# Feed-forward quantisation of an attention block: product and maximum in one VectorE operation, half of the gates quantised on GpSimd, later maxima spread by TensorE

## The chip, the cores and the metric

One core of a Trainium2 chip runs the whole kernel. The metric is the device time of one execution in microseconds (us), the median of several runs. The engines are called as in the profile: PE is TensorE, DVE is VectorE, ACT is ScalarE, POOL is GpSimd, SP issues DMAs.

## What is computed

A token contraction, one attention block with 16 heads and a gated feed-forward block over h of 8 batches x 640 tokens x 256. Only the feed-forward part (256 to 768 to 256) is touched by the change. Its reference, with the layer-normed h as x:

```python
def act_qdq(x):                       # one scale for the whole tensor
    qmax = 2.0 ** 15 - 1.0
    scale = jnp.maximum(jnp.max(jnp.abs(x)) / qmax, 1e-12)
    return jnp.clip(jnp.round(x / scale), -qmax - 1.0, qmax) * scale
x = act_qdq(x)
up = act_qdq(x @ lpbq_dequant(w_up).T)
gate = act_qdq(x @ lpbq_dequant(w_gate).T)
sig = fixed_qdq_u16(jax.nn.sigmoid(gate))
gate = act_qdq(gate * sig)
o = act_qdq(gate * up)
return o @ lpbq_dequant(w_down).T
```

Each act_qdq needs the largest absolute value of its whole tensor before the first element of it can be quantised. That cuts the work into stages.

## The kernel before

Everything up to the layer norm of the attention's result takes the first 1631 us and stays as it is. The code is written per engine, with semaphores between the engines; what an engine does, it does in the order of the code. After that come these stages:

- **Gate stage.** 48 units (UNITS), each one of 8 batches (b) and one of 6 blocks of 128 gate features (f), 128 partitions x 640 tokens. DVE quantises x batch by batch (`quantise_x`, L1445: xq to 16-bit integers, L1448; its high half as float16, L1451; its low half, L1453), one batch ahead. PE makes 12 matmuls per unit (L782) into a ring of three pairs of PSUM banks, ACT copies a unit to G (L997), DVE takes the largest absolute value of each partition (L1459).
- **First scale.** DVE joins the 48 maxima (`tensor_max`, L1421), POOL reduces them over the partitions (`all_max`, L448), and DVE makes the scale from it (`quant_scale`).
- **Gate/up stage.** PE makes the 48 up units. Per unit ACT copies the up unit to ubuf (L997), quantises the gate (gq, L1015) and takes its sigmoid (sg, L1017); POOL quantises the sigmoid (sq, L457); DVE multiplies gq by sq into G (L1483), takes the maximum of ubuf (L1485) and that of the product (L1487). SP stores ubuf to HBM (L363).
- **Second and third scale.** The same way by POOL (L448), two values.
- **Product stage.** 30 groups of 1024 columns, two at a time. SP loads u (L374), ACT quantises the product (tq, L1024) and u (uq, L1026), DVE multiplies them (L1503) and takes the maxima (L1507).
- **Fourth scale, then the down projection** (L1519 to L1530 on DVE, L796 on PE).

## Time and profile before

| what | us |
|---|---|
| median of 3 runs | 2011.01 (2010.57 to 2017.58) |
| the profiled execution | 2011.91 |
| its span, first to last instruction | 2010.1 |
| PE busy in the span | 1766.5 (88%) |
| DVE busy | 1481.5 (74%) |
| ACT busy | 1140.1 (57%) |
| POOL busy | 1015.0 (50%) |

The busy times are of the whole span, most of it attention. For a change in the last 380 us they say little, and the rows further down are taken stage by stage. An engine's busy time is the time in which it had at least one instruction; waiting instructions are not counted.

### The profile page before, as it was taken

Reading aid. Unit: us, or ns where it says so; the run is one execution under the profiler, and the core shown is the slowest. Engines: PE = TensorE matmul, PEld = TensorE weight load, DVE = VectorE, ACT = ScalarE, POOL = GpSimd, SP = SyncE. Lnnn points to the kernel's source line nnn. Section 1 sums busy time; section 2 is a strip of 40 time slices with the busy share of each in tenths; the row PEclk is TensorE's granted clock in tenths of the full one; section 3 lists DMA queues with packets and bytes.
Section 4 is the critical chain, followed back from the end, with each engine's and each line's share of the span. In section 5 each row is a group of like instructions: output and inputs, shape, how many; then the busy total and the mean of one; then the engine's idle time right before and its main releaser. Section 6 shows DMA issues by size and latency. Waiting matters only on the chain.

```text
span 2010.1 us, 39689 instructions
## 1 busy us (share of the span) xinstructions
PE 1766.5 (88%) x14812; PEld 1020.5 (51%) x14812; DVE 1481.5 (74%) x2009; ACT 1140.1 (57%) x1785; POOL 1015.0 (50%) x717
## 2 busy tenths in 40 slices
PE   6998899998999999899989989998999879782079
PEld 5775444554554455455545544554554357541068
DVE  5696666678677767866786787678678656698976
ACT  0454566565656655665666566566656524797900
POOL 0034667666666666666666667666666600231000
PEclk8999999999999999999999999999999989996579
DMA  7340001000100100010010001000100100234623
GB/s 285 126 160 27 27 14 34 15 15 14 45 17 15 40 17 18 15 41 15 20 30 24 15 19 43 14 15 17 44 15 14 47 14 0 92 150 153 221 94 125
DMA packets 68496, 105.85 MB, mean 53 GB/s; under 512 B 11248, under 2 KB 51824, under 8 KB 68336
## 3 DMA queue, kind: packets, MB, share of 16 engines
q1 hardware_dynamic: 56224, 85.43, 13.2%
q10 hardware_dynamic: 10704, 12.99, 1.8%
q0 software_dynamic: 1408, 5.24, 0.8%
q8 instruction: 106, 1.74, 0.3%
q14 instruction: 54, 0.44, 0.1%
HBM read 51.52 MB, written 31.46 MB: 41 GB/s over the span
## 4 chain that ended last, share of the span: by engine, by line
PE 56%; issue 13%; DVE 13%; ACT 10%; POOL 3%; SPq 2%; ACTq 1%; DMA 1%; DVEq 0%; POOLq 0%
PE ps L578 13%; PE ps L564 13%; PE ps L520 8%; PE ps L607 5%; ACT probs L864 4%; PE ps L796 4%; PE ps L598 4%; PE ps L476 3%; PE ps L541 3%; DVE nmax L1229 3%; POOL psum_p L442 3%; ACT gq L1015 2%; SPq L346 2%; PE ps L589 2%; DVE o_norm L1253 1%
## 5 line engine op out<-in xcount | busy, mean ns | idle before, releaser
L864 ACT ACTIVATE probs<-ps,sc 128x640 f32<-128x640 f32 x640 | 508.3, 794 | 528.6 <-PE ps L564 528.6
L442 POOL TENSOR_TENSOR psum_p<-psum_p,probs 128x640 f32<-128x640 f32 x384 | 593.3, 1545 | 255.5 <-ACT probs L864 241.4
L1229 DVE TENSOR_REDUCE nmax<-ps 128x2 f32<-128x640 f32 x640 | 522.1, 816 | 194.1 <-PE ps L541 186.2
L578 PE MATMUL ps<-probs,v_part 128*64 128x320 f32 x2560 | 415.4, 445 | 0.0
L442 POOL TENSOR_TENSOR psum_p<-probs 128x640 f32<-128x640 f32 x128 | 202.8, 1584 | 230.4 <-ACT probs L864 230.4
L578 PEld LDWEIGHTS ps<-probs,v_part 128*64 128x64 f32 x2560 | 155.3, 136 | 161.2 <-issue 75.8
L541 PE MATMUL ps<-KH,QH 64*128 64x320 f16 x1280 | 194.4, 300 | 45.8 <-DVE nmax L1229 45.0
L564 PE MATMUL ps<-QH,KL 64*128 64x320 f16 x1280 | 192.3, 297 | 0.0
L564 PE MATMUL ps<-QH,dk_hi 64*128 64x320 f16 x1024 | 158.9, 307 | 19.3 <-ACT probs L864 14.9
L564 PEld LDWEIGHTS ps<-QH,dk_hi 64*128 64x128 f16 x1024 | 49.7, 93 | 219.8 <-ACT probs L864 111.8
L564 PE MATMUL ps<-QL,dk_hi 64*128 64x320 f16 x1024 | 153.7, 296 | 0.0
L796 PE MATMUL ps<-down_hi,oh 128*128 128x256 f16 x240 | 66.7, 278 | 99.0 <-DVE ol L1523 99.0
L1240 DVE RECIPROCAL inv<-sums 128x320 f32<-128x320 f32 x64 | 137.1, 2143 | 8.9 <-ACT sums L914 8.9
L476 PE MATMUL ps<-w,xbuf 128*128 128x256 f32 x512 | 119.1, 391 | 20.6 <-ACT h_all L820 10.1
L1253 DVE TENSOR_TENSOR o_norm<-o_raw,inv_all 128x640 f32<-128x640 f32 x63 | 115.2, 1828 | 24.3 <-DMA inv_all<-inv 23.0
L598 PE MATMUL ps<-wv_hi,X 128*128 128x256 f16 x640 | 120.8, 273 | 0.2 <-DVE X L1205 0.2
L541 PEld LDWEIGHTS ps<-KH,QH 64*128 64x128 f16 x1280 | 63.0, 94 | 112.5 <-DVE nmax L1229 82.5
L476 PEld LDWEIGHTS ps<-w,xbuf 128*128 128x128 f32 x512 | 99.0, 197 | 35.3 <-issue 10.5
L448 POOL PARTITION_ALL_REDUCE sc<-sc x4 | 1.5, 367 | 194.7 <-DVE sc L1421 187.7
L1217 DVE SCALAR_TENSOR_TENSOR QL<-ps,b_scaled,QH 128x640 f16<-128x640 f32 x64 | 56.6, 884 | 55.2 <-ACT QH L871 55.2
L520 PE MATMUL ps<-X,wk_hi 128*128 128x320 f16 x512 | 92.9, 304 | 0.0
L520 PE MATMUL ps<-X,wq_hi 128*128 128x320 f16 x512 | 92.2, 303 | 0.0
(211 smaller groups left out, 3430.0 us busy)
## 6 DMA issues: line engine op xcount, KB each, us to landing
inv_all<-inv SPq DMA_DIRECT2D x504, 40.0 KB, 1.9
xbuf<-x_t SPq DMA_DIRECT2D x32, 512.0 KB, 3.5
u_scratch<-ubuf SPq DMA_DIRECT2D x48, 320.0 KB, 2.2
uin<-u_scratch SPq DMA_DIRECT2D x30, 512.0 KB, 3.4
h_scratch<-h_all POOLq DMA_DIRECT2D x8, 640.0 KB, 3.9
h<-h_scratch SPq DMA_DIRECT2D x8, 640.0 KB, 4.4
h_scratch<-h SPq DMA_DIRECT2D x8, 640.0 KB, 3.5
hin<-h_scratch SPq DMA_DIRECT2D x10, 512.0 KB, 4.9
```

The source lines that it names most:

```text
L442: pool.tensor_tensor(dst, src, probs[:, N % RING, :, :], ALU.add).then_inc(sum_done, 1)
L476: last = mm(ps[:, bank, 0:D], xbuf[i][:, k, d, :], w2[:, k, d, :], start=n == 0, stop=n == KT * DC - 1)
L520: last = mm(proj[:, half, 0:HT], lhs(wt, part), rhs(xp, part, half), start=n < 2, stop=n >= 10)
L541: last = mm(peak[:, h, :], QH[S % SETS][rows, t * 128:(t + 1) * 128], KH[S % SETS][rows, half * HT:(half + 1) * HT], start=True, stop=True)
L564: last = mm(score[:, h, :], lhs[rows, :], rhs[rows, :], start=j == 0 and n == 0, stop=n == len(passes) - 1, skip_group_check=j > 0)
L578: last = mm(av[64 * h:64 * h + 64, :], v_part[S // 2 % 2][:, j, c:c + 64], probs[:, N % RING, h, :], start=j == 0, stop=j == TT - 1)
L598: last = mm(small[:, (j % 2) * 256:(j % 2) * 256 + 256], X[:, at_x:at_x + 128], wt[:, k, c * 256:(c + 1) * 256], start=n == 0, stop=n == 5)
L796: last = mm(ps[:, 4 * k + j, 0:D], ot[k][:, f, j * 128:(j + 1) * 128], wt[:, f * D:(f + 1) * D], start=m == 0, stop=m == 3 * FT - 1)
L864: fn(probs[:, N % RING, :, :], score, ACT.Exp, scale=S_SCORE).then_inc(prob_ready, 1)
L1229: v.tensor_reduce(nmax[:, S % 2, 2 * t:2 * t + 2, half], peak, op=ALU.max, axis=AX.X, negate=True).then_inc(top_free, 1)
L1240: v.reciprocal(inv[:, :], sums[:, :]).then_inc(inverted, 1)
L1253: v.tensor_tensor(two(o_norm[:, :]), two(o_raw[S % 2][:, :]), inv_all[:, :, :], ALU.mult).then_inc(o_normed, 1)
```

## The change

- The product and its maximum become one operation, `tensor_tensor_reduce`. It stores minus the product and keeps the maximum of that and 0, so it finds the most negative product only. The most positive one belongs to the largest gate value, since both factors grow with the gate: DVE takes a maximum without absolute value of every gate unit (`gate_top`, 36 of them in the gate stage, 4 between reduction and scale, 8 in the gate/up stage), and that single value goes through the same quantisation (gq_top, sg_top, sq_top) and joins pmax as its 49th column. The multiplier of the products gets a minus sign.
- The quantised gates of odd units are made by POOL instead of ACT; gq is a ring of three.
- In the gate stage ACT makes xq and its high half for batches 1 to 7; DVE makes only the low half, after the fourth unit of the batch before.
- In the product stage groups go by three, with three buffers, and POOL quantises each third u.
- For the scales after the gate/up stage and after the product stage PE turns the column of maxima into a row, DVE takes its maximum, and a matmul with ones spreads it over the partitions.
- The loops of these stages are written out, except that of the product stage on ACT, DVE and SP.

```diff
@@ -119,7 +119,13 @@
-        pmax = place("pmax", [128, UNITS], F32)
+        pmax = place("pmax", [128, UNITS + 1], F32)
+        gpos = place("gpos", [128, UNITS], F32)
+        gtop = place("gtop", [128, 1], F32)
+        gq_top = place("gq_top", [128, 1], I16)
+        sg_top = place("sg_top", [128, 1], F32)
+        sq_top = place("sq_top", [128, 1], U16)
+        top_row = place("top_row", [1, 2], F32)
...
-        gq = [place(f"gq{i}", [128, T], I16, a) for i in range(2)]
+        gq = [place(f"gq{i}", [128, T], I16, a) for i in range(3)]
...
+        uin = [place(f"uin{i}", [128, GC], F32, a) for i in range(3)]
+        uq = [place(f"uq{i}", [128, GC], I16, a) for i in range(3)]
+        tq = [place(f"tq{i}", [128, GC], I16, a) for i in range(3)]
...
+            for k in range(3):
                 sp.dma_start(uin[k][:, :], u_dram[:, k * GC:(k + 1) * GC]).then_inc(u_loaded[k], 16)
...
-                    sp.wait_ge(uq_ready, 2 * (c - 1) + k + 1)
...
+            with sp.Fori(1, NG // 3) as c:
+                for k in range(3):
+                    sp.wait_ge(uq_ready[k], c)
+                    sp.dma_start(uin[k][:, :], u_dram[:, bass.ds(c * 3 * GC + k * GC, GC)]).then_inc(u_loaded[k], 16)
...
@@ -448,15 +456,35 @@
                 pool.partition_all_reduce(sc[:, 18 + 2 * k:18 + 2 * k + width], sc[:, 30:30 + width], 128, RMAX).then_inc(red_done, 1)
             all_max(0)
             all_max(1)
-            with pool.Fori(0, UNITS // 2) as c:
...
-                    pool.wait_ge(sg_ready, n + 1)
...
-                    pool.tensor_scalar(sq[k][:, :], sg[k][:, :], 65536.0, 1.0, ALU.mult, ALU.mult).then_inc(sq_ready, 1)
-            all_max(2)
...
+            unit_g = lambda n: G[:, n % FT, n // FT * T:n // FT * T + T]
+            def gate_quantised(n):
+                if n >= 3:
+                    pool.wait_ge(p_ready, n - 2)
+                pool.tensor_scalar(gq[n % 3][:, :], unit_g(n), S_GM, 1.0, ALU.mult, ALU.mult).then_inc(odd_gq_ready, 1)
+            def sigmoid_quantised(n):
+                pool.wait_ge(sg_ready, n + 1)
+                if n >= 2:
+                    pool.wait_ge(p_ready, n - 1)
+                pool.tensor_scalar(sq[n % 2][:, :], sg[n % 2][:, :], 65536.0, 1.0, ALU.mult, ALU.mult).then_inc(sq_ready, 1)
+            pool.wait_ge(scales_ready, 2)
+            for n in range(UNITS):
+                if n % 2 == 0:
+                    gate_quantised(n + 1)
+                sigmoid_quantised(n)
+                if n == 20:
+                    pool.wait_ge(gtop_ready, 1)
+                    pool.tensor_scalar(gq_top[:, :], gtop[:, :], S_GM, 1.0, ALU.mult, ALU.mult).then_inc(gq_top_ready, 1)
+                if n == 24:
+                    pool.wait_ge(sg_top_ready, 1)
+                    pool.tensor_scalar(sq_top[:, :], sg_top[:, :], 65536.0, 1.0, ALU.mult, ALU.mult).then_inc(sq_top_ready, 1)
+            pool.wait_ge(scales_ready, 3)
+            for c in range(NG // 3):
+                pool.wait_ge(u_loaded[2], 16 * (c + 1))
+                pool.wait_ge(t_ready, 3 * c + 3)
+                pool.tensor_scalar(uq[2][:, :], uin[2][:, :], S_UM, 1.0, ALU.mult, ALU.mult).then_inc(uq_ready[2], 1)
...
@@ -784,6 +812,18 @@
                                         m += 1
                         last.then_inc(unit_done, 1)
             pe.wait_ge(unit_copied, 3 + 2 * UNITS)
+            def spread_tops(k, n):
+                pe.wait_ge(red_ready, k + 1)
+                for i in range(n):
+                    last = nc.tensor.transpose(ps[0:1, 4 + k, i * 128:(i + 1) * 128], sc[:, 30 + i:31 + i], ident[:, :])
+                last.then_inc(tops_turned, 1)
+                pe.wait_ge(tops_reduced, k - 1)
+                mm(ps[:, 4 + k, 256:256 + n], ident[0:1, 0:1].to_broadcast([1, 128]), top_row[0:1, 0:n], start=True, stop=True).then_inc(tops_spread, 1)
+            spread_tops(2, 2)
+            spread_tops(3, 1)
...
@@ -998,32 +1038,45 @@
             act.wait_ge(h2_stored, 16 * B)
             act.sem_inc(unit_copied, 3)
-            with act.Fori(0, B) as b:
...
+            for n in range(UNITS):
+                b, f = divmod(n, FT)
+                if f == 1 and b + 1 < B:
+                    act.wait_ge(xl_ready, b + 1)
+                    fn(xq[:, :], X32[:, (b + 1) * (XB // 2):(b + 1) * (XB // 2) + KT * T], ACT.Copy, scale=S_XI).then_inc(xq_chain, 1)
+                if f == 2 and b + 1 < B:
+                    act.wait_ge(xq_chain, b + 2)
+                    fn(X[:, (b + 1) * XB:(b + 1) * XB + KT * T], xq[:, :], ACT.Copy).then_inc(xh_ready, 1)
+                copy_unit(n, f, G[:, f, b * T:(b + 1) * T])
             fn(warm[:, :], ones[:, 0:1], ACT.Sigmoid)
-            with act.Fori(0, B) as b:
...
-                    act.wait_ge(p_ready, n + 1)
-                    fn(gq[f % 2][:, :], G[:, f, bass.ds(b * T, T)], ACT.Copy, scale=S_GM).then_inc(gq_ready, 1)
...
+            act.wait_ge(scales_ready, 2)
+            for n in range(UNITS):
+                f = n % FT
+                if n >= 3:
+                    act.wait_ge(u_stored[f % 3], 16 * (n // 3))
+                    act.wait_ge(u_max, n - 2)
+                copy_unit(UNITS + n, f, ubuf[f % 3][:, :])
+                if n % 2 == 0:
+                    if n >= 3:
+                        act.wait_ge(p_ready, n - 2)
+                    fn(gq[n % 3][:, :], G[:, f, n // FT * T:n // FT * T + T], ACT.Copy, scale=S_GM).then_inc(gq_ready, 1)
+                    act.wait_ge(gq_ready, n // 2 + 1)
+                else:
+                    act.wait_ge(odd_gq_ready, n // 2 + 1)
+                if n >= 2:
+                    act.wait_ge(sq_ready, n - 1)
+                fn(sg[n % 2][:, :], gq[n % 3][:, :], ACT.Sigmoid, scale=S_G).then_inc(sg_ready, 1)
+                if n == 22:
+                    act.wait_ge(gq_top_ready, 1)
+                    fn(sg_top[:, :], gq_top[:, :], ACT.Sigmoid, scale=S_G).then_inc(sg_top_ready, 1)
             act.wait_ge(scales_ready, 3)
...
+            with act.Fori(0, NG // 3) as c:
+                for k in range(3):
+                    act.wait_ge(t_ready, 3 * c + k + 1)
+                    fn(tq[k][:, :], Gf[:, bass.ds(c * 3 * GC + k * GC, GC)], ACT.Copy, scale=S_TM).then_inc(tq_ready, 1)
+                    if k < 2:
+                        act.wait_ge(u_loaded[k], 16 * (c + 1))
+                        fn(uq[k][:, :], uin[k][:, :], ACT.Copy, scale=S_UM).then_inc(uq_ready[k], 1)
...
@@ -1415,24 +1468,30 @@
             scale_link = Ready(dve, scale_chain)
...
+            def tensor_max(k, parts, between=lambda: None):
                 for n, p in enumerate(parts):
                     ins = v.tensor_reduce(sc[:, 30 + n:31 + n], p, op=ALU.max, axis=AX.X)
                     if n < len(parts) - 1:
                         scale_link(ins, wait=False)
                 ins.then_inc(red_ready, 1)
+                between()
+                if k >= 2:
+                    m = len(parts)
+                    dve.wait_ge(tops_turned, k - 1)
+                    v.tensor_reduce(top_row[0:1, 0:m], ps[0:1, 4 + k, 0:128 * m].rearrange("p (m n) -> p m n", n=128), op=ALU.max, axis=AX.X).then_inc(tops_reduced, 1)
+                    dve.wait_ge(tops_spread, k - 1)
+                    return [ps[:, 4 + k, 256 + n:257 + n] for n in range(m)]
                 dve.wait_ge(red_done, k + 1)
                 return [sc[:, 18 + 2 * k + n:19 + 2 * k + n] for n in range(len(parts))]
...
+            def quant_scale(top, unit, scale, mult, sign=1.0):
                 scale_link(v.tensor_scalar(S_TMP, top, unit, 1.0 / QMAX16, ALU.mult, ALU.mult))
                 scale_link(v.tensor_scalar(scale, S_TMP, 1e-12, None, ALU.max))
                 scale_link(v.reciprocal(S_ALL, scale))
...
+                return v.tensor_scalar(mult, S_ALL, unit, sign, ALU.mult, ALU.mult)
...
@@ -1442,69 +1501,74 @@
             dve.wait_ge(scales_ready, 1)
             dve.wait_ge(last_x_ready, TT)
-            def quantise_x(b):
...
-                v.tensor_scalar(xq[:, :], X32[:, bass.ds(b * (XB // 2), KT * T)], S_XI, None, ALU.mult).then_inc(xq_chain, 1)
...
-                v.tensor_copy(part(0), xq[:, :]).then_inc(xh_ready, 1)
+            part = lambda b, hl: X[:, b * XB + hl * KT * T:b * XB + (hl + 1) * KT * T]
+            def low_of_x(b):
                 dve.wait_ge(xh_ready, b + 1)
...
+                v.tensor_tensor(part(b, 1), xq[:, :], part(b, 0), ALU.subtract).then_inc(xl_ready, 1)
+            unit_g = lambda n: G[:, n % FT, n // FT * T:n // FT * T + T]
+            def gate_max(n):
+                dve.wait_ge(unit_copied, 3 + n + 1)
+                v.tensor_reduce(gmax[:, n:n + 1], unit_g(n), op=ALU.max, axis=AX.X, apply_absolute_value=True).then_inc(g_max, 1)
+            def gate_top(n):
+                v.tensor_reduce(gpos[:, n:n + 1], unit_g(n), op=ALU.max, axis=AX.X).then_inc(g_pos, 1)
+            TOPS = 36
...
-            quantise_x(0)
...
-                quantise_x(b + 1)
...
+            v.tensor_scalar(xq[:, :], X32[:, 0:KT * T], S_XI, None, ALU.mult).then_inc(xq_chain, 1)
+            dve.wait_ge(xq_chain, 1)
+            v.tensor_copy(part(0, 0), xq[:, :]).then_inc(xh_ready, 1)
+            low_of_x(0)
+            for n in range(UNITS):
+                b, f = divmod(n, FT)
+                gate_max(n)
+                if n < TOPS:
+                    gate_top(n)
+                if f == 3 and b + 1 < B:
+                    low_of_x(b + 1)
             dve.wait_ge(g_max, UNITS)
...
+            top, = tensor_max(1, [gmax[:, :]], lambda: [gate_top(n) for n in range(TOPS, TOPS + 4)])
             scale_link(v.scalar_tensor_tensor(S_RED, pow2[:, 5:6], 1.0 / W_SCALE, S_X, ALU.mult, ALU.mult))
             quant_scale(top, S_RED, S_G, S_GM).then_inc(scales_ready, 1)
-            dve.sem_inc(p_ready, 2)
-            dve.sem_inc(u_max, 3)
...
-                    v.tensor_tensor(g, gq[f % 2][:, :], sq[f % 2][:, :], ALU.mult).then_inc(p_ready, 1)
...
-                    v.tensor_reduce(pmax[:, bass.ds(n, 1)], g, op=ALU.max, axis=AX.X, apply_absolute_value=True).then_inc(p_max, 1)
...
+            for n in range(UNITS):
+                dve.wait_ge(sq_ready, n + 1)
+                v.tensor_tensor_reduce(out=unit_g(n), in0=gq[n % 3][:, :], in1=sq[n % 2][:, :], scale=-1.0, scalar=0.0, op0=ALU.mult, op1=ALU.max,
+                                       accum_out=pmax[:, n:n + 1]).then_inc(p_ready, 1)
+                dve.wait_ge(unit_copied, 3 + UNITS + n + 1)
+                v.tensor_reduce(umax[:, n:n + 1], ubuf[n % 3][:, :], op=ALU.max, axis=AX.X, apply_absolute_value=True).then_inc(u_max, 1)
+                if TOPS + 4 + n < UNITS:
+                    gate_top(TOPS + 4 + n)
+                if n == 12:
+                    dve.wait_ge(g_pos, UNITS)
+                    v.tensor_reduce(gtop[:, :], gpos[:, :], op=ALU.max, axis=AX.X).then_inc(gtop_ready, 1)
+                if n == 30:
+                    dve.wait_ge(sq_top_ready, 1)
+                    v.tensor_tensor(pmax[:, UNITS:UNITS + 1], gq_top[:, :], sq_top[:, :], ALU.mult).then_inc(p_max, 1)
+            dve.wait_ge(p_max, 1)
+            dve.wait_ge(p_ready, UNITS)
+            dve.wait_ge(u_max, UNITS)
             u_top, p_top = tensor_max(2, [umax[:, :], pmax[:, :]])
             scale_link(v.scalar_tensor_tensor(S_RED, pow2[:, 4:5], 1.0 / W_SCALE, S_X, ALU.mult, ALU.mult))
             scale_link(quant_scale(u_top, S_RED, S_U, S_UM))
             scale_link(v.tensor_scalar(S_RED, S_G, 1.0 / 65536, None, ALU.mult))
...
-            dve.sem_inc(t_ready, 2)
...
+            quant_scale(p_top, S_RED, S_T, S_TM, -1.0).then_inc(scales_ready, 1)
+            dve.sem_inc(t_ready, 3)
+            with dve.Fori(0, NG // 3) as c:
+                for k in range(3):
+                    dve.wait_ge(tq_ready, 3 * c + k + 1)
+                    dve.wait_ge(uq_ready[k], c + 1)
+                    v.tensor_tensor(Gf[:, bass.ds(c * 3 * GC + k * GC, GC)], tq[k][:, :], uq[k][:, :], ALU.mult).then_inc(t_ready, 1)
+                for k in range(3):
+                    dve.wait_ge(t_ready, 3 * c + k + 4)
+                    v.tensor_reduce(omax[:, bass.ds(c * 3 + k, 1)], Gf[:, bass.ds(c * 3 * GC + k * GC, GC)], op=ALU.max, axis=AX.X, apply_absolute_value=True).then_inc(t_max, 1)
             dve.wait_ge(t_max, NG)
             top, = tensor_max(3, [omax[:, :]])
             scale_link(v.tensor_scalar(S_RED, S_T, S_U, None, ALU.mult))
```

Two places in the order of the instructions, first DVE in the gate/up stage, one unit. `G` is the product, `umax` and `pmax` are the maxima of u and of the product. Before (the loop's body, first unit):

```order
L1483 ISA [waits sq_ready,sg_ready]
L1483 TENSOR_TENSOR G<-gq_154,sq_158 128x640
L1484 REGISTER_ALU
L1485 ISA [waits unit_copied]
L1485 TENSOR_REDUCE umax<-ubuf_150 128x1
L1486 REGISTER_ALU
L1487 REGISTER_ALU [waits p_ready]
L1487 TENSOR_REDUCE pmax<-G 128x1
```

Of the change, units 0 and 1:

```order
L1541 ISA G,pmax<-gq_160,sq_165 128x640 [waits sq_ready]
L1541 ISA pmax 128x1
L1544 TENSOR_REDUCE umax<-ubuf_156 128x1 [waits unit_copied]
L1517 TENSOR_REDUCE gpos<-G 128x1
L1541 ISA G,pmax<-gq_161,sq_166 128x640 [waits sq_ready]
L1541 ISA pmax 128x1
```

Two passes over 640 columns of the product have become one, with a tiny second instruction that writes pmax. The row of gpos stands in units 0 to 7 only.

Second, POOL from the first reductions on. Before:

```order
L448 ISA
L448 ISA sc<-sc 128x1 [waits red_ready] x2
L451 UNCONDITIONAL_BRANCH
L451 ISA
L457 ISA [waits sg_ready,p_ready]
L457 TENSOR_SCALAR sq_158<-sg_156 128x640
L454 REGISTER_ALU
L457 TENSOR_SCALAR sq_159<-sg_157 128x640 [waits sg_ready,p_ready]
L451 REGISTER_ALU
L451 COMPARE_AND_BRANCH
L448 ISA
L448 ISA sc<-sc 128x2 [waits red_ready]
```

Of the change:

```order
L456 ISA
L456 ISA sc<-sc 128x1 [waits red_ready] x2
L464 ISA
L464 TENSOR_SCALAR gq_161<-G,sc 128x640 [waits scales_ready]
L470 TENSOR_SCALAR sq_165<-sg_163 128x640 [waits sg_ready]
L470 TENSOR_SCALAR sq_166<-sg_164 128x640 [waits sg_ready]
L464 TENSOR_SCALAR gq_160<-G,sc 128x640 [waits p_ready]
```

The two reductions are followed by an ISA row without a wait and then by three operations per pair of units instead of two; the later reductions are gone.

## Rows read from the trace of the kernel before

**Rows 1.** Busy time by stretch: length, then busy us (x instructions) of each engine.
```profile
1631.00:1716.00 85.00, 80.04 (x576) 57.10 (x576) 55.02 (x75) 33.58 (x49) 0.38 (x1) 0.95 0.02 8
...
1731.00:1835.90 104.90, 77.42 (x504) 47.24 (x504) 104.87 (x145) 98.56 (x137) 33.31 (x46) 0.93 0.37 147
...
1842.00:1917.50 75.50, 0.00 (x0) 0.00 (x0) 69.30 (x61) 65.71 (x60) 0.00 (x0) 0.50 0.64 202
...
1925.00:2010.00 85.00, 81.02 (x720) 71.43 (x717) 57.67 (x67) 0.00 (x0) 0.00 (x0) 0.96 0.35 111
```

**Rows 2.** Timeline of one gate/up unit: start, length (us), engine, line, operation.
```profile
1781.03 0.81 DVE L1483 TENSOR_TENSOR G<-gq,sq 128x640 int16 x1
1781.51 0.68 ACT L997 ACTIVATE ubuf<-ps 128x640 f32<-128x640 f32 x1
1781.76 0.81 DVE L1485 TENSOR_REDUCE umax<-ubuf 128x640 f32 x1
1781.88 0.72 POOL L457 TENSOR_SCALAR sq<-sg 128x640 uint16<-128x640 f32 x1 [1.63 <-DVE G L1483]
1782.09 0.82 ACT L1015 ACTIVATE gq<-G,sc 128x640 int16 x1
...
1782.94 0.83 ACT L1017 ACTIVATE sg<-gq,sc 128x640 f32<-128x640 int16 x1
...
1783.67 0.68 ACT L997 ACTIVATE ubuf<-ps 128x640 f32<-128x640 f32 x1
```

**Rows 3.** Timeline where the gate/up stage begins.
```profile
1718.39 0.35 POOL L448 PARTITION_ALL_REDUCE sc<-sc  x1 [86.24 <-DVE sc L1421]
...
1721.30 0.83 ACT L1017 ACTIVATE sg<-gq,sc 128x640 f32<-128x640 int16 x1
...
1729.42 1.42 POOL L457 TENSOR_SCALAR sq<-sg 128x640 uint16<-128x640 f32 x2 [10.68 <-issue]
1730.37 1.15 DVE L1483 TENSOR_TENSOR G<-gq,sq 128x640 int16 x1 [10.55 <-POOL sq L457]
```

**Rows 4.** Groups of DVE instructions during attention (160 to 1600 us): busy us, mean ns.
```profile
L1253 DVE TENSOR_TENSOR o_norm<-o_raw,inv_all 128x640 f32<-128x640 f32 x62 | 113.6, 1833 | 17.8 <-DMA inv_all<-inv 16.5 <-ACT o_raw L897 1.2
```

**Rows 5.** Timeline of DVE after attention, with POOL idle.
```profile
1619.38 0.89 DVE L1258 SCALAR_TENSOR_TENSOR o_lo<-o_norm,b_scaled,o_hi 128x640 f16<-128x640 f32 x1 [0.90 <-ACT o_hi L906]
...
1625.15 0.34 DVE L1115 BATCH_NORM_AGGREGATE bn<-bn 128x2 f32<-128x6 f32 x4
```

**Rows 6.** Timeline in the gate stage.
```profile
1661.09 0.83 DVE L1453 TENSOR_TENSOR X<-xq,X 128x1280 int16 x1
...
1664.33 0.70 ACT L997 ACTIVATE G<-ps 128x640 f32 x1 [0.93 <-PE ps L782]
...
1665.96 0.70 ACT L997 ACTIVATE G<-ps 128x640 f32 x1 [0.93 <-PE ps L782]
...
1666.84 0.82 DVE L1459 TENSOR_REDUCE gmax<-G  x1 [0.81 <-ACT G L997]
```

**Rows 7.** Timeline between the gate/up stage and the product stage.
```profile
1839.70 0.37 POOL L448 PARTITION_ALL_REDUCE sc<-sc  x1 [6.95 <-issue]
1840.11 0.16 DVE L1491 SCALAR_TENSOR_TENSOR sc<-pow,sc 128x1 f32<-128x1 f32 x1 [3.96 <-POOL sc L448]
```

**Rows 8.** Timeline where the product stage begins.
```profile
1842.50 1.15 ACT L1024 ACTIVATE tq<-G,sc 128x1024 int16 x1 [10.69 <-DVE sc L1434]
1843.56 1.13 ACT L1026 ACTIVATE uq<-uin,sc 128x1024 int16<-128x1024 f32 x1
...
1844.90 1.23 DVE L1503 TENSOR_TENSOR G<-tq,uq 128x1024 int16 x1 [2.67 <-ACT uq L1026]
...
1848.12 2.34 DVE L1507 TENSOR_REDUCE omax<-G  x2
```

**Rows 9.** Instructions of line L763, turns on PE: ns minimum/median/maximum.
```profile
L763 PE MATMUL ps<-ident,xn x10: 417/417/444, 1628.8 to 1630.7; 128*128 128x128 f32 x10
```

**Rows 10.** Timeline between the product stage and the down projection.
```profile
1918.35 0.21 DVE L1510 TENSOR_SCALAR sc<-sc 128x1 f32<-128x1 f32 x1 [0.50 <-POOL sc L448]
```

78 lines of the change are left out of this document (5 added, 73 removed).

## The prediction

> **What bounds the kernel now.** I read the busy time by stage first. Up to about 1631 us nothing is touched, so only the feed-forward part counts, and the stretches of [rows 1] show who is full in each of its stages. In the gate stage (1631 to 1716) PE is busy 80.0 of 85.0 us while DVE has 55.0. In the gate/up stage (1731 to 1835.9) DVE is busy 104.87 of 104.90 us, with ACT at 98.6 and PE at 77.4. In the product stage (1842 to 1917.5) DVE has 69.3 of 75.5. In the down projection (1925 to 2010) PE has 81.0 of 85. So VectorE sets two stages of four and TensorE the other two. ACT is nearly as full as DVE in the gate/up stage, so a relief of DVE alone would be worth almost nothing there.
>
> Next the timeline of one unit in the middle of the gate/up stage [rows 2]. On DVE the product L1483 starts at 1781.03, the maximum L1485 at 1781.76: 0.73 from start to start although a row's own length is 0.81. Three such operations make 2.19 us per unit. On ACT the steps are 0.58 (copy of the up unit), 0.85 (quantised gate), 0.73 (sigmoid): 2.16 us per unit.
>
> Then the ends of the stages. POOL's reduction over partitions ends at 1718.74 and its next operation starts at 1729.42, 10.68 us that the trace calls issue [rows 3], though the sigmoid that it reads was there at 1722.13. The other way round it is 6.95 us: from the last sq at 1832.75 to the reduction at 1839.70, for which DVE sits idle 3.96 us [rows 7]. I read both as POOL making ready code of another kind.
>
> **Gate stage: +1.8 us.** A unit comes every 1.63 us (copies at 1664.33 and 1665.96) and its maximum starts 0.88 us after its copy [rows 6]. DVE loses xq and its cast (to ACT) and gains a second maximum for 36 units: per batch 12 x 0.73 + 0.83 = 9.6 us against PE's 6 x 1.63 = 9.8. It fits, just. ACT gains two passes over 1280 columns per batch, about 1.35 us each if its 640 columns at 0.82 are extended by the slope to 1024 columns at 1.15 [rows 2, 8]; with six copies that is 7 us of 9.8, and the three-deep PSUM ring takes a copy that comes 1.4 us late. But the low half of the next batch now stands behind both maxima of unit 3: 0.88 + 2 x 0.73 + 0.83 = 3.17 us after the copy of unit 3 starts, plus 0.1 for the signal, while PE wants it at 2 x 1.63 less the 0.3 us by which I estimate that it runs ahead of the copy, 2.97. Six batches wait 0.3 us each: 1.8 (bounds 0 and 3.5).
>
> **Hand-over to the gate/up stage: -3.3 us.** In the loop that goes, POOL's preparation stood behind the wait for the sigmoid (the row `L457 ISA [waits sg_ready,p_ready]`), and 1722.1 + 7.2 is 1729.4. In the new order the ISA row stands ahead of the wait, as before L448, where the answer was 6.95 us. I take 7.1 from the end of the reduction: 1718.74 + 1.8 + 7.1 = 1727.6, then the odd unit's gate 0.70, sq(0) 0.72, and 0.23 to DVE (1730.14 to 1730.37 in [rows 3]): the first product starts at 1729.3. Before it was issued at 1730.37 but ran 1.15 us, 0.42 more than its 0.73 steps, so I count it from 1730.8. That is -1.5 with the 1.8 from above in it, so -3.3. If the full 10.68 remains, this term is +0.3. The four maxima that DVE now makes between the reduction and the scale (4 x 0.73 = 2.9 us) put the scale at 1724.1 and the first sigmoid at 1726.4, both ahead of 1728.3 (with 1.1 us of arithmetic for the scale, and 2.3 on ACT from copy to sigmoid): nothing, as long as POOL's preparation covers them; without that cover they cost 2.4 us.
>
> **Gate/up stage: -8.7 us.** Three engines compete. DVE per unit: fused product 0.73, plus the second instruction that the order shows for it (`ISA pmax`, the reading of the maximum), which no row shows; its bounds are 0.06 (spacing of the tiny operations of [rows 5]: 0.34 us for four, 0.17 for one) and 0.25; I take 0.10 since it is as tiny as those. With the up maximum 0.73 that is 1.56. ACT: 2.16 less half of 0.85, 1.74. PE: 1.63. POOL: one and a half operations of 0.70, 1.05.
>
> But products and POOL shut each other out. In [rows 3] the first product runs 1.15 us, until 0.68 us after the second POOL operation has ended (1730.84). In attention, where POOL is busy most of the time, the TENSOR_TENSOR L1253 takes 1833 ns for 640 columns [rows 4], where L1483 takes 0.81 us for as many. The Trainium skill, SBUF — State Buffer, "Who interferes with whom", says that a DVE instruction with two SBUF inputs and a GpSimd instruction that reads SBUF exclude each other for whole instructions; the trace agrees, by those 1833 against 810 ns.
> So a pair of units holds the common port 2 x 0.83 + 3 x 0.70 = 3.76 us, 1.88 per unit, more than any engine. Hand-overs of 0.23 us stay uncovered now and then. Bounds: 1.74 (ACT alone, no collision) and 1.88 + 0.23 = 2.11 (every hand-over of a product uncovered); I take 1.95, nearer to the port's own sum, because the up maximum lies in most of the gaps.
> The first eight units still carry a positive maximum each (units 40 to 47), and there DVE leads: 0.83 + 2 x 0.73 = 2.29. Sum: 8 x 2.29 + 39 x 1.95 + 1.56 for the last + 0.3 for the small operations of the top = 96.3 us, against 105.0 before (1730.8 to the stage's end at 1835.8). PE never stops for long: 1.63 against 1.95. The stores of the up units go from one per 2.19 to one per 1.95 us, with a ring of three buffers: free.
>
> **Maximum before the product stage: -1.9 us.** Two turns on PE, cold after its last unit, so the 417 ns of [rows 9] and a second one about 0.23 behind: 0.65; the row maximum over 256 columns in PSUM 0.4; the small matmul 0.3; four signals between engines of 0.13 to 0.2 (0.23 at the longest in [rows 3]): 0.7. The last three are estimates. Together 2.1 (bounds 1.5 and 3.0) against 3.96 [rows 7].
>
> **Product stage: -3.9 us.** Every third conversion of u goes to POOL, and the ring has three places. DVE then runs through: R-to-R spacing is 2.34 - 1.21 = 1.13 us [rows 8], six per pass, ten passes: 67.8 us; ACT needs 5 x 1.06 = 5.3 of 6.8. In the first pass ACT starts from nothing and costs DVE about 1.1. That makes 68.9 against 72.8 (1844.90 to 1917.7, that is 1918.35 less 0.50 of waiting and 0.18 of its last reduction). Covers: POOL's conversion falls into the three maxima, since it waits for the third product; the loads go from 2 per 5.0 to 3 per 6.8 us, 231 GB/s, and each has 6.8 us to come.
>
> **Maximum before the down projection: +1.2 us.** There POOL needed 0.50 us [rows 10], having done nothing since; PE's way takes about 1.7.
>
> **Sum.** 1.8 - 3.3 - 8.7 - 1.9 - 3.9 + 1.2 = -14.8. The profiled execution took 2011.9 (span 2010.1); 1997.1, and since the median of the runs lies 0.9 below it, 1996.
>
> **Rivals.**
> *The fused operation runs at half rate.* It has two 16-bit integer inputs, one product and one running maximum per column. Then it takes 1.40 + 0.10 us, the port needs (3.0 + 2.1)/2 = 2.55 per unit, and the stage grows by 39 x 0.60 + 8 x 0.67 + 0.7 = 29.5: 2026, slower than before. It decides from about 1.15 us for the fused pair of instructions on: 47 x 0.31 eats the 14.8. Against it: L1258, a scalar_tensor_tensor with two SBUF inputs that are not both 16-bit, takes 0.89 us alone [rows 5], which is no second pass over 640 columns; but it keeps no maximum. Chance 12%.
> The Trainium skill, Vector Engine (DVE) Microarchitecture Reference, "Points that are easy to get wrong", has a rule for just this: the two-tensor form with two non-bf16 SBUF sources halves throughput, since both read ports are used and none is left for the accumulator. By that rule the time would be this rival's; the row of L1258 speaks against it.
> *No collision.* Only sigmoid and copies pace the loop, 1.74 per unit: 8 us less, 1988. For it: in [rows 2] POOL and product alternate with no visible loss. Chance 15%.
> *POOL's preparation stays 10.7 us.* 2000. Chance 13%.
> *Collisions eat the gain.* If POOL's queue of three operations per pair always gets in first, the loop runs at 2.2 us per unit as now, held by the port instead of DVE: 39 x 0.25 = 9.8 more, 2006. Chance 15%.
> The forecast itself: 45%.
>
> **How the numbers follow.** About 0.5% (10 us) is what a measurement here can tell from no change, so faster means below 2001. The forecast and "no collision" lie there, and half of the POOL case: 0.67. The rest of it and "collisions eat the gain" are within: 0.21. Half rate is slower: 0.12. The range goes from 1986 (1.74 per unit and no wait in the gate stage) to 2008 (2.11 per unit, 10.7 us of preparation, 1.5 more in the small steps, all at once, or the fourth rival); the half-rate case is left out.
>
> **What would show it.** Right: in the new profile the product rows at about 0.8 us plus a tiny one, start to start of units 1.9 to 2.0 after the eighth, POOL's first operation at about 1727.6, the down projection starting about 15 us earlier, at the same length. Wrong: product rows above 1.1 us; rows of the gate stage more than 0.3 us apart from the 1.63 rhythm at each batch; POOL still starting at 1729 or later; DVE idle before the products with POOL as releaser in every unit, or a product stage still at 5 us per two groups.

## The result and the profile after

The changed kernel takes 1987.9 us in the median of 4 runs (1986.3 to 1989.6), the kernel before 2010.8 (2010.0 to 2017.6): a ratio of 0.988, 95% interval 0.9863 to 0.9897. The forecast was 1996, with a range of 1986 to 2008. So the sign holds, the gain is 23 us where 15 were expected, and the range holds by 1.9 us at its lower end. The profiled execution took 1989.6 us, with a span of 1987.8 (2010.1 before).

The timeline of DVE gives the length of each stage in both traces. Each row counts from the start of one DVE instruction to the start of another. There is one exception: as in the prediction, the first product of the kernel before counts from 1730.8, not from its row's start at 1730.37. The 4.8 us from the first use of the second scale to the first product of the product stage are the same in both and left out.

| stage, from what to what | before | after | change | forecast |
|---|---|---|---|---|
| gate: first xq to the maximum of gmax | 84.6 | 87.1 | +2.5 | +1.8 |
| hand-over: to the first product | 12.7 | 8.95 | -3.75 | -3.3 |
| gate/up: to the maximum of umax | 105.0 | 87.5 | -17.5 | -8.7 |
| maximum: to the first use of the result | 4.3 | 2.2 | -2.1 | -1.9 |
| product: first product to the maximum of omax | 72.8 | 69.7 | -3.0 | -3.9 |
| maximum: to the first oq | 2.2 | 3.1 | +0.9 | +1.2 |

The six make -23.0 against the forecast -14.8. The gate/up stage alone is 8.8 us off; the other five nearly cancel. (Attention ended 1.4 us later in the second trace and the down projection was 0.7 shorter, which together with -23.0 gives the -22.3 of the spans; the change touches neither.)

First the busy time by stretch, as in [rows 1] (PE, weight loads, DVE, ACT, POOL, then clock, DMA share, GB/s):

```profile
1632.00:1720.00 88.00, 81.28 (x579) 56.78 (x578) 71.39 (x97) 49.35 (x64) 0.38 (x1) 0.95 0.02 8
1731.00:1816.80 85.80, 74.37 (x516) 48.53 (x516) 85.80 (x151) 80.56 (x117) 63.10 (x72) 0.99 0.46 176
1825.40:1895.20 69.80, 0.00 (x0) 0.00 (x0) 68.82 (x61) 50.74 (x48) 10.06 (x9) 0.50 0.63 210
```

DVE is still "busy" for every microsecond of the gate/up stage. That reading misleads: the groups of that stage (line, engine, operation | busy us, mean ns | idle before) show that part of it is waiting inside an instruction. That waiting instructions are not counted as busy, as the section on the time before says, holds for those that wait for a semaphore. It does not hold for those that have started and wait for the port that DVE and POOL share.

```profile
L1541 DVE CUSTOM_DVE_ANT_0 G<-gq,sq 128x640 f32<-128x640 int16 x48 | 48.9, 1020 | 4.9 <-POOL sq L470 4.9
L1544 DVE TENSOR_REDUCE umax<-ubuf 128x1 f32<-128x640 f32 x47 | 38.0, 809 | 0.0
...
L1541 DVE DVE_READ_ACCUMULATOR2_ANT pmax<- 128x1 f32 x47 | 3.6, 77 | 0.0
...
L470 POOL TENSOR_SCALAR sq<-sg 128x640 uint16<-128x640 f32 x48 | 45.4, 947 | 17.5 <-ACT sg L1067 14.6 <-DVE pmax L1541 2.5
L464 POOL TENSOR_SCALAR gq<-G,sc 128x640 int16<-128x640 f32 x24 | 19.0, 794 | 11.9 <-issue 6.8 <-DVE pmax L1541 5.2
```

The timeline of one pair of units shows which (start, length, engine, line):

```profile
1780.24 0.81 DVE L1541 CUSTOM_DVE_ANT_0 G<-gq,sq 128x640 f32<-128x640 int16 x1
...
1780.48 0.69 ACT L1037 ACTIVATE ubuf<-ps 128x640 f32<-128x640 f32 x1
...
1780.66 0.97 POOL L470 TENSOR_SCALAR sq<-sg 128x640 uint16<-128x640 f32 x1 [0.51 <-ACT sg L1067]
...
1780.98 0.08 DVE L1541 DVE_READ_ACCUMULATOR2_ANT pmax<- 128x1 f32 x1
1780.98 0.81 DVE L1544 TENSOR_REDUCE umax<-ubuf 128x1 f32<-128x640 f32 x1
1781.07 0.82 ACT L1061 ACTIVATE gq<-G,sc 128x640 int16<-128x640 f32 x1
...
1781.61 0.79 POOL L464 TENSOR_SCALAR gq<-G,sc 128x640 int16<-128x640 f32 x1
...
1781.71 1.37 DVE L1541 CUSTOM_DVE_ANT_0 G<-gq,sq 128x640 f32<-128x640 int16 x1
1781.92 0.83 ACT L1067 ACTIVATE sg<-gq,sc 128x640 f32<-128x640 int16 x1
...
1782.66 0.68 ACT L1037 ACTIVATE ubuf<-ps 128x640 f32<-128x640 f32 x1
...
1782.83 0.83 POOL L470 TENSOR_SCALAR sq<-sg 128x640 uint16<-128x640 f32 x1 [0.42 <-ACT sg L1067]
...
1783.24 0.82 ACT L1067 ACTIVATE sg<-gq,sc 128x640 f32<-128x640 int16 x1
...
1783.74 0.81 DVE L1541 CUSTOM_DVE_ANT_0 G<-gq,sq 128x640 f32<-128x640 int16 x1
```

Read it by starts. A pair takes 1783.74 - 1780.24 = 3.50 us (3.47 in the mean of the units from 8 on). ACT goes from ubuf to ubuf, 1780.48 to 1783.96 (the next copy), without a gap. And the products and POOL's operations take turns without a gap too: product until 1780.98; sq (its row starts at 1780.66 and ends at 1781.63); gq until about 1782.3, which is when the second product must have begun in order to end at 1783.01 (its row is 1.37 long where an undisturbed one has 0.81); sq until 1783.66; next product. Two resources are full in the same 3.5 us, ACT and the shared port. DVE's own work is neither of them: two products at 0.74 and two maxima at 0.73 make 2.94 us.

### The profile page after: what moved, and what is told of

Read it like the earlier page. It is cut to its first block, busy times and chain, and to the rows that moved or that the text cites. A ratio compares the mean times of both kernels' runs of the same rounds, so it can differ in the third digit from the quotient of the medians.

```text
span 1987.8 us, 38900 instructions
## 1 busy us (share of the span) xinstructions
PE 1766.4 (89%) x14819; PEld 1022.1 (51%) x14819; DVE 1481.9 (75%) x2047; ACT 1123.4 (57%) x1766; POOL 1055.2 (53%) x751
## 3 DMA queue, kind: packets, MB, share of 16 engines
q8 instruction: 106, 1.74, 0.4%
## 4 chain that ended last, share of the span: by engine, by line
PE 61%; DVE 18%; ACT 8%; issue 5%; POOL 3%; SPq 2%; ACTq 1%; DMA 1%; DVEq 0%; POOLq 0%
PE ps L606 13%; PE ps L592 13%; PE ps L548 8%; PE ps L635 5%; ACT probs L904 5%; PE ps L810 4%; PE ps L836 4%; PE ps L626 4%; PE ps L504 3%; PE ps L569 3%; POOL psum_p L450 3%; DVE nmax L1282 3%; DVE G L1541 2%; SPq L354 2%; DVE umax L1544 2%
## 5 line engine op out<-in xcount | busy, mean ns | idle before, releaser
L592 PE MATMUL ps<-QH,dk_hi 64*128 64x320 f16 x1024 | 159.0, 307 | 19.2 <-ACT probs L904 14.8
L1275 DVE TENSOR_TENSOR KL<-k,KH 128x128 f16<-128x128 f32 x64 | 18.7, 293 | 94.8 <-ACT k L915 94.8
L626 PE MATMUL ps<-wv_lo,X 128*128 128x256 f16 x320 | 87.2, 273 | 0.0
```

The costliest lines, as they stand in the source:

```text
L592: last = mm(score[:, h, :], lhs[rows, :], rhs[rows, :], start=j == 0 and n == 0, stop=n == len(passes) - 1, skip_group_check=j > 0)
L626: last = mm(small[:, (j % 2) * 256:(j % 2) * 256 + 256], X[:, at_x:at_x + 128], wt[:, k, c * 256:(c + 1) * 256], start=n == 0, stop=n == 5)
```

## Experiments

All but b1 are the changed kernel with one thing altered; b1 is the kernel before with one instruction added. Beside them the kernel before took 2017.4 us (e1 to e4), 2016.4 (b1, e5, e6, the first e8) and 2014.5 (the last four) in the median, not 2010.8 as in the first result, so ratios and stage lengths count, not times across these three sets. The part ahead of the change varies as well: xq starts between 1628.8 and 1634.9 us in the fourteen traces. e3, e4 and e5 have one execution each and are read by their stages; their spans were 1984.8, 1986.4 and 1979.4 us.

**e1: all gates quantised on ACT.**
```diff
-                if n % 2 == 0:
-                    gate_quantised(n + 1)
                 sigmoid_quantised(n)
```
and on ACT the gq operation for every n.

> The changed kernel with all 48 gates quantised on ScalarE again; product and maximum stay one operation. Theory (after the eighth unit ScalarE's own work sets the pace, 3.51 us per pair of units, and the common port of VectorE and GpSimd would allow 3.5): ScalarE then needs 2.17 us per unit, so 39 units x 0.42 = 16 us more, about 2004. Rival 1 (fusing the product and its maximum was worth the gain by itself, VectorE being the full engine): no more than 2 us slower, about 1988 to 1990. Rival 2 (the port alone sets the pace, so that taking a third of GpSimd's work away helps): faster than 1988.

2001.0 us, ratio 0.9917 (0.9888 to 0.9946). The gate/up stage takes 103.3 us, 15.8 more than with the split (16 were expected). ACT steps ubuf, gq, sg every 2.17 us as in [rows 2], and DVE, although relieved, only waits more:

```profile
1780.45 0.82 DVE L1536 CUSTOM_DVE_ANT_0 G<-gq,sq 128x640 f32<-128x640 int16 x1 [0.60 <-POOL sq L470]
...
1782.61 0.82 DVE L1536 CUSTOM_DVE_ANT_0 G<-gq,sq 128x640 f32<-128x640 int16 x1 [0.60 <-POOL sq L470]
```

The fused operation without the split, and with eight positive maxima in this stage, is worth 1.7 us of it (105.0 to 103.3).

**e2: product and maximum apart, gates still split.**
```diff
-                v.tensor_tensor_reduce(out=unit_g(n), ..., op0=ALU.mult, op1=ALU.max, accum_out=pmax[:, n:n + 1])
+                v.tensor_tensor(unit_g(n), gq[n % 3][:, :], sq[n % 2][:, :], ALU.mult).then_inc(p_ready, 1)
...
+                v.tensor_reduce(pmax[:, n:n + 1], unit_g(n), op=ALU.max, axis=AX.X, apply_absolute_value=True).then_inc(p_max, 1)
```
with the 48 positive maxima gone. The top is taken from gmax, the maxima of absolute values; its small operations stay.

> The changed kernel with the product and its maximum as two VectorE operations again and without the 48 maxima of the positive gates; odd gates stay on GpSimd. Theory: VectorE needs 3 x 0.73 = 2.19 us per unit plus what collisions take (up to 0.56 per pair), so the stage from first product to reduction takes 105 to 118 us instead of 87.5; the gate stage loses its waits at the batches (-2.5 us). Together 2003 to 2016. Rival (moving gates to GpSimd gave the gain by itself): 1985 to 1990.

2005.8 us, ratio 0.9936 (0.9914 to 0.9958). The stage takes 109.5, more than the 105.0 of before: a unit takes 2.28 us, which is DVE's three operations at 0.73 plus 0.09 of waiting for POOL in the product (its rows have a mean of 0.89 us from the ninth on, where the kernel before has 0.81). The gate stage is back at 84.6. So each half of the pair gives little or does harm by itself in this stage (-1.7, +4.5), and both together give -17.5. Two engines were nearly full: 2.19 us per unit on DVE, 2.16 on ACT.

**e3, e4, e5: who paces the 3.5 us?** From unit 8 on, the sigmoid (e3), POOL's sq (e4) or both (e5) work on half of their columns:
```diff
-                fn(sg[n % 2][:, :], gq[n % 3][:, :], ACT.Sigmoid, scale=S_G).then_inc(sg_ready, 1)
+                w = T if n < 8 else HT
+                fn(sg[n % 2][:, 0:w], gq[n % 3][:, 0:w], ACT.Sigmoid, scale=S_G).then_inc(sg_ready, 1)
```

> From the ninth unit on ScalarE takes the sigmoid of 320 of 640 columns only, the rest of sg is left as it was. ScalarE's pair falls from 3.51 to about 2.97 us. Theory (ScalarE and the port both stand at 3.5): pair stays at 3.5, time within 1 us. Rival 1 (ScalarE alone): the pair falls to TensorE's 3.26, 5 us less. Rival 2 (port alone): pair stays.

> From the ninth unit on GpSimd quantises 320 of 640 columns of the sigmoid only, the rest of sq is left as it was. The port's pair falls from 3.5 to about 2.8 us. Theory (both at 3.5): the pair stays at 3.5, product rows fall from a mean of 1.02 us towards 0.85. Rival 1 (ScalarE alone): stays too. Rival 2 (port alone): pair falls to TensorE's 3.26, 5 us less.

> Both halvings of the last two runs together (sigmoid and its quantisation of 320 of 640 columns from the ninth unit on). Theory (ScalarE and port both at 3.5 us per pair): only now the pair falls, to TensorE's 3.26, 39 x 0.12 = 5 us less. Rival (something else paces the loop: stores of u, the PSUM ring, VectorE): pair stays at 3.5.

The stage takes 88.3, 86.5 and 82.5 us, against 87.5 (87.5 to 87.6 in the five traces in which it is unaltered). The 39 units from the ninth to the last but one take, per pair, 3.52 (e3), 3.43 (e4) and 3.22 us (e5), against 3.47 in the changed kernel. Taking a third off the length of ACT's sigmoid (823 to 557 ns) gives nothing, since the products then wait longer (a mean of 1082 ns from unit 8 on instead of 1049). Taking half of the columns off POOL's sq in e4 was expected to give nothing either; it gives 1.0 us, so ACT alone would allow a slightly shorter pair than the port does. Both together give 5.0 us, and 1.61 us per unit, which is close to PE's rhythm of 1.63 in [rows 6]. So ACT and the turns between POOL and product hold the loop jointly, within 0.1 us per pair, and PE stands 0.13 us per unit behind.

**b1: the kernel before, with one tiny POOL operation right behind the reduction.**
```diff
             all_max(1)
+            pool.tensor_scalar(amax[:, 7:8], ones[:, 0:1], 1.0, 1.0, ALU.mult, ALU.mult)
```

> The kernel before, with one tiny GpSimd tensor_scalar (128 x 1, into an unused column) right behind its second reduction over partitions, with no wait ahead of it. Theory (the idle time of GpSimd behind a reduction is a preparation of about 6.8 us for the other kind of instruction, which starts only when the code reaches it, in the loop behind the wait for the sigmoid): the tiny operation runs 6.8 us after the reduction, the first quantised sigmoid starts at about 1725.6 instead of 1729.4, and the time is 3.5 to 4 us less, 2007. Rival (the preparation takes 10.7 us wherever it stands, or the first turn of the loop costs it): first quantised sigmoid at 1729.4 or later, 2011.

2011.8 us, ratio 0.9973 (0.996 to 0.9985). The timeline of POOL:

```profile
1719.20 0.35 POOL L448 PARTITION_ALL_REDUCE sc<-sc  x1 [86.33 <-DVE sc L1422]
1726.50 0.19 POOL L451 TENSOR_SCALAR amax<-ones 128x1 f32<-128x1 f32 x1 [6.95 <-issue]
1726.66 1.42 POOL L458 TENSOR_SCALAR sq<-sg 128x640 uint16<-128x640 f32 x2
```

The 10.68 us of [rows 3] become 6.95, and the hand-over shrinks by 3.6 where the change's new order gave 3.75: one line gives nearly all of it. The preparation begins once an operation of the other kind comes up; in [rows 3] it came up only behind the wait for the sigmoid. The rival, 10.7 us wherever it stands, falls. In the other direction, ahead of the second scale, this trace has 7.75 us (1830.01 to 1837.76) where the kernel before had 6.95, though nothing there was altered. Its product stage took 85.5 us instead of 72.8, also unaltered; more of that under e9.

**e6: POOL's reductions over partitions back in both later places.**
```diff
+            all_max(2)
             pool.wait_ge(scales_ready, 3)
...
+            all_max(3)
...
-            spread_tops(2, 2)
-            spread_tops(3, 1)
```

> The changed kernel with the third and fourth scale's maxima reduced over partitions by GpSimd again. Theory (each change of kind on GpSimd costs 6.8 to 7 us, counted from the end of its work before): the reduction can start 6.95 us after the last quantised sigmoid, so the scales before the product stage come 3.4 us later; GpSimd's first conversion of u is just in time or up to 1 us late; the last reduction has its preparation behind it and is 0.9 us faster than TensorE's way. Together 2.5 us more, up to 3.5. Rival (the 3.96 us before were something else, and GpSimd's way is as quick as for the other scales, 0.5 us): 2.4 us less.

Ratio 0.9874 (0.9858 to 0.9891) at 1990.65 us. The first maximum takes 5.55 us instead of 2.16, the second 0.86 less, and the first pass of the product stage 8.69 us, where the other ten traces with three buffers have 7.8:

```profile
1820.75 0.37 POOL L456 PARTITION_ALL_REDUCE sc<-sc  x1 [6.91 <-issue]
1827.97 1.11 POOL L488 TENSOR_SCALAR uq<-uin,sc 128x1024 int16<-128x1024 f32 x1 [6.85 <-DVE G L1568]
```

Both directions of the switch cost 6.9 us. The second row names DVE as releaser, but its 6.85 us again run from the end of the reduction at 1821.12. POOL's conversion is needed only for the third product, which hides most of this, not all. It now starts 0.07 us ahead of the second product, and DVE's row of the second and third product is 3.25 us long instead of 2.36, probably by the shared port: the first pass is 0.9 us longer. Together that is 3.4 + 0.9 - 0.9 = 3.4 us, at the upper end of what was expected (2.5, up to 3.5). The ratio's interval overlaps that of the changed kernel, so the verdict rests on the stages.

**after_again, e7, e8, e9.** The changed kernel again; the low half of x ahead of the positive maximum (e7); the same with 47 positive maxima in the gate stage, one behind its reduction and none in the gate/up stage (e8); and the product stage by twos (e9). after_again, e7, e9 and the second run of e8 (e8_again) ran together on one chip; e8 had run once before, on another. The edit of e7:
```diff
+                if f == 3 and b + 1 < B:
+                    low_of_x(b + 1)
                 if n < TOPS:
                     gate_top(n)
-                if f == 3 and b + 1 < B:
-                    low_of_x(b + 1)
```
In e8 the condition of the positive maximum, behind the moved lines, is in effect n < 47:
```diff
+                if n < 42 or n < 47 and n > 41:
+                    gate_top(n)
...
-            top, = tensor_max(1, [gmax[:, :]], lambda: [gate_top(n) for n in range(TOPS, TOPS + 4)])
+            top, = tensor_max(1, [gmax[:, :]], lambda: gate_top(47))
...
-                if TOPS + 4 + n < UNITS:
-                    gate_top(TOPS + 4 + n)
```
e9, on ACT, and likewise in the loops of DVE and of the loads, with POOL's conversion gone:
```diff
-            with act.Fori(0, NG // 3) as c:
-                for k in range(3):
+            with act.Fori(0, NG // 2) as c:
+                for k in range(2):
...
-                    if k < 2:
```

> The changed kernel once more, beside the next three on one chip, so that they can be compared with it and not only with the kernel before. Expected: 1986 to 1990 us, a ratio to the kernel before of 0.986 to 0.99, and the stages of the first trace again within 0.5 us each: gate stage 87.1, hand-over 8.9, gate/up 87.5, maximum 2.2, product 69.7 us.

> The changed kernel, with only the low half of the next batch's x put ahead of the positive maximum of unit 3 in the gate stage; the list of positive maxima is as in the changed kernel. Theory (the wait of about 0.5 us at each batch comes from the low half standing behind that maximum): batches at 9.78 us instead of 10.3, gate stage 85.0 to 86.0 instead of 87.1, gate/up stage unchanged at 87.5 (eight maxima still stand in it), in all 1986.5, 1.0 to 2.0 us below the changed kernel of the same job. Together with the version that also empties the gate/up stage of the eight maxima (1980.4) this splits its gain into 1.5 and 3.6. Rival (the wait comes from the copies of the next x on ScalarE between the unit copies): gate stage stays at 87.

> The changed kernel with the low half of x ahead of the positive maximum of unit 3 in each batch, and all maxima of the positive gates but the last in the gate stage. Theory: the waits at six batches go (-3.0 us), and the first eight units of the gate/up stage run at 1.75 us instead of 2.27 (-4.1): about 7 us less, 1981. Rival (VectorE is too full in the gate stage for 11 more maxima, its 1.46 us per unit plus the low half against 1.63 of TensorE): the waits stay or grow and at most 3 us are won.

> The version with the low half of x first and with 47 of the 48 positive maxima made in the gate stage, once more beside the changed kernel on one chip. If its gain is the stage lengths read before (gate stage 1.5 less, gate/up stage 3.6 less, hand-over 0.5 more), it is 4.5 to 7.5 us faster than the changed kernel of this job: 1979 to 1983 us. If the earlier difference was one between chips, they are equal.

> The changed kernel, with its product stage as in the kernel before: two groups per pass, two buffers for the loads of u, all conversions on ScalarE. Theory (the step to three groups with one conversion on GpSimd is what gave 3 us in this stage): product stage 72.8 us instead of 69.7, everything else unchanged, 1991 us, 3 us above the changed kernel. If the loads of u land later than 3.4 us after their issue, the stage of two buffers grows further, up to the 85.5 us seen in one trace, and the ring of three does not; then the difference is between 3 and 15 us and the waits for it stand on ScalarE with a DMA as releaser. Rival (the three-place ring brings nothing, the stage got shorter since the maxima over partitions and the first loads changed): product stage 70 us, time as the changed kernel.

The changed kernel: 1989.0 us (1984.2 to 1990.7), stages 87.1, 9.3, 87.55, 2.2, 70.2, as expected. e7: 1984.3 us (1982.2 to 1986.1), gate stage 84.4, a gain of 2.7 where about 1 to 2 were expected; gate/up 87.5, unchanged. Its median is 4.7 us below the changed kernel's, also more than the expected 1.0 to 2.0. The stages account for 2.7 of that; the two ranges of times overlap, so the rest is not shown to belong to the edit. In the changed kernel the first copy of each batch but the first and the last comes late, and in e7 it does not. The copies on ACT, of the changed kernel (first fence) and of e7 (second):

```profile
1659.41 0.70 ACT L1037 ACTIVATE G<-ps 128x640 f32<-128x640 f32 x1 [0.93 <-PE ps L810]
1661.52 0.70 ACT L1037 ACTIVATE G<-ps 128x640 f32<-128x640 f32 x1 [1.40 <-PE ps L810]
...
1671.76 0.70 ACT L1037 ACTIVATE G<-ps 128x640 f32<-128x640 f32 x1 [1.39 <-PE ps L810]
```

```profile
1659.61 0.70 ACT L1037 ACTIVATE G<-ps 128x640 f32<-128x640 f32 x1 [0.93 <-PE ps L810]
...
1669.39 0.70 ACT L1037 ACTIVATE G<-ps 128x640 f32<-128x640 f32 x1 [0.93 <-PE ps L810]
```

A batch takes 10.24 us or a little more there and 9.78 here. The rival, the copies of x on ACT, falls: they are in e7 too.

e8: 1980.35 us (ratio 0.982, 0.9803 to 0.9836) and, beside the changed kernel, 1981.3 (1979.3 to 1982.7). In the second trace the gate stage takes 84.6 and the gate/up stage 83.9: the first eight units no longer carry a maximum. It beats both kernels, the changed one by 7.7 us on the same chip. In the first trace the gate stage was 85.6, half of the expected 3 us gained; the rest stood in the first batch (11.14 us instead of 10.15) and was gone in the second trace. About as much (1.1 us) stands in the first batch of e3 and e5, whose edits do not touch this stage, so it is not e8's.

e9: 1992.0 us (1990.9 to 1996.5), 3.0 above the changed kernel in the median, as expected. Its profiled execution was the slowest of the four (1996.5), with a product stage of 76.5 us. The waits on ACT in that stage, and the loads (KB, median us to landing):

```profile
ACT uq L1073 <- DMA uin<-u_scratch: 8.2, 21, 0.7
...
uin<-u_scratch SPq DMA_DIRECT2D x28, 512.0 KB, 3.7
```

The same of the changed kernel, where loads even take longer:

```profile
ACT uq L1079 <- DMA uin<-u_scratch: 0.5, 1, 0.5
...
uin<-u_scratch SPq DMA_DIRECT2D x27, 512.0 KB, 3.9
```

The three traces with two buffers stand in the order of their loads: 3.4 us (before) make 72.8 us, 3.7 (e9) 76.5, 4.4 (b1) 85.5, that is 4.85, 5.10 and 5.70 us per pass of two. ACT waited for loads 2.2 us in 7 places before, 8.2 in 21 places in e9, 18.0 in 27 places in b1. So the loads hold most passes in e9 and nearly all in b1; before, DVE's own four operations (4.5 of the 4.85 us) came close behind. With three buffers, loads of 3.8 to 4.1 us leave the stage at 69.4 to 70.9 us. e9 takes the third buffer and POOL's share of the conversions away together; which of the two is worth how much was not tried.

## Why the forecast was right in sign and too small

**Gate/up stage, -17.5 instead of -8.7: the mis-sized term.** "Sum: 8 x 2.29 + 39 x 1.95 + 1.56 for the last" was the step. The first eight units took 1749.12 - 1730.97 = 18.15 us (18.3 forecast) and the last 1.7. The 39 between took 67.7, 1.736 each: 39 x 0.214 = 8.3 of the 8.8 us, and the 0.3 charged beside them for the small operations of the top is inside the 67.7. The mechanism was named rightly (product and POOL shut each other out, as the rows of 1.37 against 0.81 us show; with a third of POOL's work gone, in e1, the products from the ninth on take 0.82 in the mean). Its price was not right. I charged a product with 0.83, its row's length; but rows overlap at their ends, and its turn is 0.73 to 0.74 from start to start, which [rows 2] had already shown and the prediction itself quoted. POOL's turns were 0.65 to 0.70. The pair is then 2 x 0.73 + 3 x 0.68 = 3.5, not 3.76. And the 0.07 per unit added for uncovered hand-overs was nothing: a waiting instruction seems to start when the other ends, as rows suggest in which POOL's operation starts 0.3 us ahead of the product's end and just runs longer. The Trainium skill, SBUF — State Buffer, "Who interferes with whom", calls the port pair that DVE shares with GpSimd an exclusive lock. The 1.37 against 0.81 us agree. The 1833 ns that the prediction set against 810 compare a float32 product with an integer one, but the same float32 rows have a shortest of 812 ns, so their length is waiting too.

**The rival "no collision"** gave the right number (1.74 per unit, 1988) for a wrong reason. Collisions are in nearly every pair; they just need the same 3.5 us as ACT. e3 and e5 tell this apart: had ACT been the only bound, e3 would have come down to PE's rhythm. The lower end of the range was built on this same 1.74, so that the result lies inside it is in part luck: it rests on two bounds that happen to meet.

**Half rate** is refuted: the fused instruction takes 0.81 us when undisturbed, a plain product's length, and the reading of its maximum 77 ns that cost next to nothing (0.10 was charged), as the next reduction starts at the same 1780.98, 0.74 us behind the product's start where a plain product has 0.73. The Trainium skill, Vector Engine (DVE) Microarchitecture Reference, "Points that are easy to get wrong", states half throughput for an instruction form S2S2D2_STT with two non-bf16 SBUF sources. The trace calls this instruction CUSTOM_DVE_ANT_0; whether it has that form no run shows. In time the rule does not show here.

**Collisions eat the gain** is refuted by the 1.74 where it asked for 2.2.

**The signs.** Three of the signs of being wrong came up, and two of them mislead. Product rows above 1.1 us are there, nearly every second one, but by waiting, not by half rate. POOL starts at 1729.44, but attention had ended 1.4 us later than before, and from the end of the reduction it is the forecast's time. The third, rows off the rhythm by more than 0.3 us at each batch, is a real miss of the gate stage (0.46 to 0.5).

**POOL's preparation**: 6.76 us against 7.1 forecast; 6.76 to 7.51 in the twelve traces with the changed order. When it begins is shown by b1; that it is code being made ready stays a reading. What the forecast called a mere cover holds as well: the four maxima in front of the scale end at 1725, the first sigmoid comes at 1727.57, and POOL starts at 1729.44.

```profile
1722.33 0.35 POOL L456 PARTITION_ALL_REDUCE sc<-sc  x1 [88.67 <-DVE sc L1474]
...
1725.05 0.15 DVE L1535 SCALAR_TENSOR_TENSOR sc<-pow,sc 128x1 f32<-128x1 f32 x1
...
1727.57 0.83 ACT L1067 ACTIVATE sg<-gq,sc 128x640 f32<-128x640 int16 x1
...
1729.44 0.79 POOL L464 TENSOR_SCALAR gq<-G,sc 128x640 int16<-128x640 f32 x1 [6.76 <-issue]
...
1730.97 0.82 DVE L1541 CUSTOM_DVE_ANT_0 G<-gq,sq 128x640 f32<-128x640 int16 x1 [4.89 <-POOL sq L470]
```

**Gate stage**: the wait that was worked out to 0.3 us per batch is 0.5; its cause is shown by e7. **Maxima**: the 2.1 was set against DVE's 3.96 us between its last row maximum and the scale, and what stands in that place now is 1.86 us (1818.81 to 1820.67); the table's 2.2 counts from the first row maximum. The chain is turn, row maximum, matmul with ones:

```profile
1818.51 0.20 DVE L1474 TENSOR_REDUCE sc<-umax 128x1 f32<-128x48 f32 x1
...
1818.97 0.59 PE L820 MATMUL ps<-ident,sc 128*1 128x128 f32 x2 [7.61 <-DVE sc L1474]
1819.59 0.41 DVE L1482 TENSOR_REDUCE top_row<-ps 1x2 f32<-1x256 f32 x1 [0.77 <-PE ps L820]
...
1820.06 0.58 PE L823 MATMUL ps<-top_row,ident 1*128 1x2 f32 x2 [0.51 <-DVE top_row L1482]
1820.67 0.16 DVE L1557 SCALAR_TENSOR_TENSOR sc<-pow,sc 128x1 f32<-128x1 f32 x1 [0.67 <-PE ps L823]
```

**Product stage**: 69.7 against 68.9. The step of 1.13 us per operation held (six of the ten passes of six operations take 6.78 or 6.79 us). The first pass took 1.0 more, the second 0.2, the last 0.1 and the fourth 0.5, where ACT waited 0.47 us for one load. The gain of 3.0 was read against a trace in which loads took 3.4 us; in e9, with 3.7, two buffers cost 6.8.

**Open.** Why loads of one size take 3.4 us in one execution and 4.4 in another was not tried. The kernel before spreads over 2011 to 2024 us beside the changed one's 1984 to 1991; the ring of two would explain it, but the times of the other executions come without a trace of their loads. The extra 0.2 to 0.75 us in the hand-over of some variants follow POOL's preparation (hand-over less preparation is 2.2 us in each trace where POOL has the odd gates), whose own spread is unexplained.

## What to carry to other kernels

Where two engines are within a few per cent of each other, price the relief of both together, and test each alone: here -1.7 and +4.5 became -17.5. For a shared port add the turns from start to start (not the lengths of rows) of all who take it, and compare the sum with the fullest engine; where, as here, there is no gap between the turns, the larger of the two is the period. Ahead of each edit, ask what stands in front of the instruction that the bounding engine waits for: moving the low half of x ahead of one maximum was worth 2.7 us of its stage, and moving eight maxima to the stage where DVE had room 3.7 more in the stage that they left.
